# First attention stage: the layer norm of x split over two slots of VectorE and ScalarE, with the norm itself on GpSimd

### Which function is being tuned?

```python
def _layernorm(x, axis=-1, eps=1e-5):
    m = jnp.mean(x, axis=axis, keepdims=True)
    v = jnp.var(x, axis=axis, keepdims=True)
    return (x - m) / jnp.sqrt(v + eps)

x = L0_attn_x                                        # (8, 2048, 1024) f32
x = x + 0.5 * _L0_ffn_ref(_layernorm(x), ...)        # two layers: windowed attention (8 heads), then MLP
x = x + _L0_attn_ref(_layernorm(x), ...)             # linear attention, 16 heads
x = x + 0.5 * _L0_ffn_ref(_layernorm(x), ...)        # the two layers again
return x

# inside _L0_ffn_ref, each layer:
#   h = shift_token(x); q, k, v = split(h @ wqkv); l2norm and rotary of q, k
#   x = x + local_attention(q, k, v) @ wo            # window 512
#   x = x + (a * gelu(g)) @ w2 + b2                  # a, g = split(layer_norm(shift_token(x)) @ w1 + b1)
```

### Which lines change?

For the tiles whose norm runs within the first attention (t + 3, t = 0 to 12), VectorE does the first half of the statistics in the slot of head 3, the second half and the aggregation in that of head 4, and no longer computes the negated mean. ScalarE does the logarithm in the slot of head 4 and the exponential in that of head 5, and neither the bias nor the norm. GpSimd computes (x - mean) * rstd as one 128x1024 tensor_scalar in f32 behind its cast of tile t + 2. The norms of the first three tiles, ahead of the stage, stay as they were.

```diff
--- before.py
+++ after.py
@@ -162,7 +162,7 @@
 
 
 SEMS = """const cpp cmask b1z
-xio0 xio1 xio2 xr0 xr1 lnvar lnln lnrs lnnb lnout spill0 spill1 yout
+xio0 xio1 xio2 xr0 xr1 lnst lnvar lnln lnrs lnnb lnout spill0 spill1 yout
 wqkv wo qsr cst0 cst1 cst2 cst3 mkt a_xc a_cast a_xT a_xs a_q a_k a_v a_sq a_ssq a_ln a_rn a_c2 a_add a_mul a_qkT a_qk a_vc
 a_S a_mx a_ex a_pT a_at a_av a_avc a_rc a_nrm a_oT a_of a_wo res
 m_st m_sh0 m_sh1 m_sh2 m_sh3 m_var m_ln m_rs nrmA nrmB nT ln2d ln2a bnd w1_0 w1_1 w1_2 w1_3 w2 mm1 gelu h2 mm2 m_res b2in b2hi b2lo b2out
@@ -488,12 +488,19 @@
                 self.pool_mul(e, g + 1)
                 if t < NT - 2:
                     self.pool_cast(e, cl, t + 2)
+                if cl == 0 and t + 3 < NT:
+                    self.pool_ln0(e, t + 3)
             else:
 
                 e.wait_ge(s["a_v"], g + 1)
                 self.pool_w1(e, cl, 0, W1B)
         self.pool_norm(e, g0 + NT - 1)
         self.pool_nrm(e, cl, 0)
+
+    def pool_ln0(self, e, t):
+        s, b = self.sems, self.lnb[:, t % 4, :]
+        e.wait_ge(s["lnrs"], t + 1)
+        e.tensor_scalar(self.xt(t), self.xio[:, t % 3, :], b[:, 12:13], b[:, 16:17], ALU.subtract, ALU.mult).then_inc(s["lnout"], 1)
 
     def pool_cast(self, e, cl, t):
         s, g = self.sems, cl * NT + t
@@ -1062,6 +1069,19 @@
         e.wait_ge(self.sems[f"xio{t % 3}"], 16 * (t // 3 + 1))
         self.dve_stat1(e, t % 4, t, self.xio[:, t % 3, :], "lnvar", "lnout")
 
+    def dve_ln0_part(self, e, t, k):
+
+        s, b, x = self.sems, self.lnb[:, t % 4, :], self.xio[:, t % 3, :]
+        if k == 0:
+            e.wait_ge(s[f"xio{t % 3}"], 16 * (t // 3 + 1))
+            if t >= 4:
+                e.wait_ge(s["lnout"], t - 3)
+            e.bn_stats(b[:, 0:6], x[:, 0:512]).then_inc(s["lnst"], 1)
+        else:
+            self.chain(e, e.bn_stats(b[:, 6:12], x[:, 512:1024]))
+            e.wait_ge(s["lnst"], t - 2)
+            e.bn_aggr(b[:, 12:14], b[:, 0:12]).then_inc(s["lnvar"], 1)
+
     def dve_ln2(self, e, t):
         e.wait_ge(self.sems["l_res"], 2 * t + 2)
         self.dve_stat1(e, t % 4, NT + t, self.xt(t), "lnvar", "lnout")
@@ -1107,8 +1127,8 @@
                     self.dve_ssq(e, g + 1)
                 if h == 5 and t:
                     self.dve_res(e, g - 1, 0, self.bank[6])
-                if h == 3 and cl == 0 and t + 3 < NT:
-                    self.dve_ln0(e, t + 3)
+                if 3 <= h < 5 and cl == 0 and t + 3 < NT:
+                    self.dve_ln0_part(e, t + 3, h - 3)
                 if t == 3 and h in (0, 4, 6):
                     self.dve_early(e, cl, h)
                 if t == NT - 1 and h in (0, 1, 2, 6):
@@ -1439,12 +1459,22 @@
         e.activation(b[:, 16:17], b[:, 15:16], AF.Exp, scale=self.nhalf).then_inc(s[rs], 1)
         e.wait_ge(s[rs], n + 1)
         e.activation(b[:, 17:18], b[:, 14:15], AF.Identity, scale=b[:, 16:17]).then_inc(s[nb], 1)
-        e.wait_ge(s[nb], n + 1)
+
+        e.wait_ge(s[nb], n + 1 - (NT - 3 if nb == "lnnb" and n >= NT else 0))
 
     def act_ln0(self, e, t):
         b = self.lnb[:, t % 4, :]
         self.act_rs1(e, t % 4, t, ("lnvar", "lnln", "lnrs", "lnnb"))
         e.activation(self.xt(t), self.xio[:, t % 3, :], AF.Identity, bias=b[:, 17:18], scale=b[:, 16:17]).then_inc(self.sems["lnout"], 1)
+
+    def act_ln0_part(self, e, t, k):
+        s, b = self.sems, self.lnb[:, t % 4, :]
+        if k == 0:
+            e.wait_ge(s["lnvar"], t + 1)
+            e.activation(b[:, 15:16], b[:, 13:14], AF.Ln, bias=self.eps5).then_inc(s["lnln"], 1)
+        else:
+            e.wait_ge(s["lnln"], t + 1)
+            e.activation(b[:, 16:17], b[:, 15:16], AF.Exp, scale=self.nhalf).then_inc(s["lnrs"], 1)
 
     def act_ln2(self, e, t):
         s, b = self.sems, self.lnb[:, t % 4, :]
@@ -1487,8 +1517,8 @@
                     self.act_av(e, i - 1)
                 if h == 1 and t < NT - 1:
                     self.act_v(e, g + 1, self.bank[6])
-                if h == 4 and cl == 0 and t + 3 < NT:
-                    self.act_ln0(e, t + 3)
+                if 4 <= h < 6 and cl == 0 and t + 3 < NT:
+                    self.act_ln0_part(e, t + 3, h - 4)
                 if h == 5 and t < NT - 1:
                     self.act_qk(e, g + 1)
                 if h == 6 and t < NT - 2:
```

### What does the profiler show before the change?

The page is one execution under the profiler, slowest core; times in us unless marked ns, Lnnn a source line. Parts: engine busy times, 40 slices in busy tenths (PEclk is TensorE's granted clock), DMA queues, the critical chain, the costliest instruction groups (busy, mean ns, idle before and its releaser), DMA issues.

```text
span 3849.0 us, 61686 instructions; the slowest of 8 cores (3815.9 to 3849.0 us)
## 1 busy us (share of the span) xinstructions
PE 3337.9 (87%) x19909; PEld 1625.3 (42%) x20256; DVE 1746.5 (45%) x3423; ACT 1275.7 (33%) x2474; POOL 991.6 (26%) x1071
## 2 busy tenths in 40 slices
PE   2888699997896999987788979959999889689999
PEld 1444344443453444433444434524444345334444
DVE  2788422213885322233355558853222278732222
ACT  2666211113663211113343346621111166421110
POOL 3333332212333331101000123333212133333120
PEclk8898799998997999987888989979999899889999
DMA  5000591850002956713100210029456100289392
GB/s 98 27 25 10 56 117 17 76 75 1 2 2 23 127 50 79 88 47 47 17 20 17 63 43 2 2 25 133 42 55 79 18 2 2 23 86 90 54 140 77
DMA packets 413563, 188.17 MB, mean 49 GB/s; under 512 B 379414, under 2 KB 379670, under 8 KB 413260
## 3 DMA queue, kind: packets, MB, share of 16 engines
q0 software_dynamic: 394272, 137.63, 35.1%
q1 hardware_dynamic: 18988, 46.59, 3.7%
HBM read 304.77 MB, written 16.79 MB: 84 GB/s over the span
## 4 chain that ended last, share of the span: by engine, by line
PE 76%; DVE 7%; issue 6%; ACT 4%; POOL 3%; DMA 3%; SPq 1%; DVEq 0%; ACTq 0%; POOLq 0%
PE PS L845 30%; PE PS L834 16%; PE PS L718 9%; PE PS L759 3%; PE PS L988 2%; PE PS L785 2%; PE PS L747 2%; PE PS L1014 2%; PE PS L770 2%; PE PS L1002 2%; POOL a_qpb L527 1%; DVE a_at L1174 1%; DMA c_Q<-c_Q 1%; DMA m_w1b<-fw 1%; PE PS L707 1%
## 5 line engine op out<-in xcount | busy, mean ns | idle before, releaser
L845 PE MATMUL PS<-m_ln,m_w1b 128*128 128x512 bf16 x5392 | 1204.1, 382 | 24.0 <-DVE m_ln L1293 7.8
L845 PEld LDWEIGHTS PS<-m_ln,m_w1b 128*128 128x128 bf16 x5504 | 540.6, 98 | 681.6 <-issue 44.2
L1215 DVE SCALAR_TENSOR_TENSOR m_h<-PS,c_b1a,m_gbf 128x512 bf16<-128x512 f32 (+1 forms) x352 | 264.1, 750 | 870.6 <-ACT m_gbf L1577 870.6
L834 PE MATMUL PS<-m_w2b,m_h 128*128 128x512 bf16 (+1 forms) x2756 | 615.7, 379 | 3.6 <-issue 0.6
L1577 ACT ACTIVATE m_gbf<-PS,c_b1g 128x512 bf16<-128x512 f32 (+1 forms) x352 | 241.8, 687 | 971.9 <-PE PS L845 971.8
L573 POOL DMA_DIRECT2D m_w1b<-fw x352 | 310.2, 889 | 964.0 <-PE PS L845 961.8
L1540 ACT ACTIVATE a_ex<-PS,a_mx 128x640 bf16<-128x640 f32 (+4 forms) x512 | 373.2, 730 | 222.8 <-DVE a_mx L1166 179.9
L718 PE MATMUL PS<-a_wqkv,a_xs 128*128 128x512 bf16 x1473 | 390.9, 400 | 33.6 <-issue 10.1
L834 PEld LDWEIGHTS PS<-m_w2b,m_h 128*128 128x128 bf16 (+1 forms) x2816 | 266.2, 98 | 347.7 <-issue 44.1
L1166 DVE TENSOR_REDUCE a_mx<-PS 128x1 f32<-128x640 f32 (+4 forms) x512 | 375.3, 734 | 45.8 <-PE PS L750 35.7
L1174 DVE TENSOR_TENSOR a_at<-PS,c_maskf 128x640 bf16<-128x640 bf16 (+4 forms) x512 | 228.9, 447 | 220.2 <-PE PS L759 215.8
(11 more groups left out here) (156 smaller groups left out, 3257.0 us busy)
## 6 DMA issues: line engine op xcount, KB each, us to landing
m_w1b<-fw POOLq DMA_DIRECT2D x336, 256.0 KB, 7.2
m_w2b<-fw POOLq DMA_DIRECT2D x84, 256.0 KB, 14.4
a_wqkv<-fw_qkv POOLq DMA_DIRECT2D x32, 384.0 KB, 13.7
n_xio<-x SPq DMA_DIRECT2D x16, 512.0 KB, 3.6
x_xr<-x SPq DMA_DIRECT2D x16, 512.0 KB, 4.7
x2spill<-c_X SPq DMA_DIRECT2D x16, 512.0 KB, 2.7
x_xr<-x2spill SPq DMA_DIRECT2D x16, 512.0 KB, 5.2
y<-c_X SPq DMA_DIRECT2D x16, 512.0 KB, 6.3
```

Source lines behind the costliest of these rows:

```text
L834: i = e.matmul(reg, self.h2[0:kj, j, tt * 128:(tt + 1) * 128], self.w2b[0:kj, j, oh * 512:(oh + 1) * 512], start=(j == 0), stop=(j == NH - 1))
L845: i = e.matmul(reg, w[:, fc, :], self.ln2[:, fc, off:off + 512], start=(fc == 0), stop=(fc == NF - 1))
L1215: e.scalar_tensor_tensor(self.h2[0:wj, j, th * 512:(th + 1) * 512], self.pa[r % 3][0:wj, :], self.b1a_pp[0:wj, l * NH + j:l * NH + j + 1], ...
```

### What were the times without the change?

| | |
|---|---|
| time, three runs | 3848.35, 4057.44, 3848.93 us; median 3848.93 us |
| the profiled execution | 3850.74 us, span of its slowest core (core 2) 3849.0 us |
| spans of the eight cores | 3815.9 to 3849.0 us, granted TensorE clock 0.928 to 0.935 |
| busy TensorE (PE) / weight loads (PEld) | 3337.9 us (87%) / 1625.3 us (42%) |
| busy VectorE (DVE) | 1746.5 us (45%) |
| busy ScalarE (ACT) | 1275.7 us (33%) |
| busy GpSimd (POOL) | 991.6 us (26%) |
| chain that ended last | PE 76%, DVE 7%, issue 6%, ACT 4%, POOL 3%, DMA 3% |

### What was expected?

The prediction took a first-attention tile as bound by the head-by-head chain through TensorE, VectorE and ScalarE. Saving 2.0 us in each of 13 tiles, 26 us, with GpSimd's norm hidden, gave 3823 us, range 3808 to 3842.

### What happened to the run time?

New time over old: 0.9893, so faster.

The changed kernel takes 3806.78 us (median of 19 runs) against 3848.84 us: 42 us less by these medians and 41 by the ratio of 0.9893 (95% interval 0.9875 to 0.9911). The cores of the changed kernel also lie closer together: spans of 3792.5 to 3799.4 us, granted TensorE clock 0.942 to 0.944.

What follows compares the result with a forecast made beforehand.

Steps and rivals of the forecast that it cites:

- The size of a tile: First attention: a tile with a layer norm falls from 20.26 to about 18.3 us, 2.0 less; over 13 tiles 26 us.
- GpSimd's norm is hidden: First attention: the new norm, 2 x 2.15 = 4.3 us, fits GpSimd's 12.6 us idle gap, ending 4 us before the division.
- The feared slowing of VectorE: First attention: GpSimd's long operation holds VectorE back or ends late, costing 4.3 us a tile; 30 us slower, 3879 us.
- Two terms, 2.2 us on VectorE and 1.3 us on ScalarE: First attention, each norm tile: statistics delay head 3's mask 2.2 us, ScalarE's norm the next exponential 1.3; 0.9 and 0.1 remain.
- 38 us is the most that can be had: First attention only: a norm costs about 2.95 us a tile (20.26 against 17.31), over 13 tiles at most 38 us.

### Why was the prediction wrong, and where it was right?

The measured gain is 41 us (ratio 0.9893, 0.9875 to 0.9911), where 26 us were forecast. It has two independent causes. In the first attention 28 us went, which the forecast had: the norm is off ScalarE and the statistics no longer stand in one piece ahead of a mask. The rest went in stages that the change doesn't touch, which it had not: 16.5 us in the linear stretch (from the last gelu of the second MLP to the first exponential of the third attention) and 1.5 in the second attention, with the second MLP 2.8 us longer and the first 1.3 shorter. These parts are medians over the cores of one execution of each kernel, the ratio is over the slowest cores of many, so they add up to a little more than 41.

- **The size of a tile: right.** The forecast was 18.3 us for a tile of the first attention with a norm, measured 18.24 in 54 of 72 steady tiles (20.26 before). With 13 tiles it gave 26 us; the first attention became 28.1 us shorter (316.6 to 288.5).
- **GpSimd's norm is hidden: right.** It was priced at 4.3 us from its 512-wide operation and took 3.78. It ends 4.6 us before GpSimd's next division. The feared slowing of VectorE by it isn't there: VectorE's maxima next to it take 0.81 and 0.82 us as ever.
- **Two terms, 2.2 us on VectorE and 1.3 us on ScalarE, of which 2.0 us would be saved: the sum was right, the terms were not.** Where TensorE's clock stays at 2.4 GHz for a whole tile, moving the norm to GpSimd with the statistics left in one slot took a tile from 20.26 to 18.67 us: ScalarE's part was worth 1.6 us, where 1.2 were forecast (1.3 less 0.1 for its two tiny operations). Splitting the statistics on top of it brought 0.4 us (18.24), where the rest of the 2.0, some 0.8, was forecast. Splitting them with the norm left on ScalarE, which then comes one head later, brought nothing (20.28): TensorE's pause of 2.31 us at the statistics is gone, but it waits 1.86 us at another place, ahead of the projections of q, k and v. So the two parts don't add, and that 2.0 came out was luck in part.
- **The clock: not in the forecast, and it counts once the norm is gone.** Behind the pause the granted clock falls in most tiles of the kernel before (0.63 over 4.6 us, five transposes in 0.72 us and not 0.44). There it cost nothing, 20.27 us with such a fall and 20.26 without, because ScalarE's norm came at the same time in both. With the norm moved alone a tile with a fall took 19.54 us and one without 18.67, and 52 of 72 tiles had one or more; with both changes 18 of 72 had one (19.06 and 18.24). With the later norm on ScalarE falls cost most, 21.71 beside 20.28 us, as they reach the projections (four of their matmuls in 1.89 us and not 1.02). So the first attention lost 17.8 us with the norm moved alone, became 19.4 us longer with the split alone, and lost 28.1 with both.
- **"38 us is the most that can be had": this step failed.** It took for granted that a change confined to one stage has its whole effect in that stage, and gave the other stages no term. Putting the instructions of the later stages back where they stood, with 52, 13 and 102 waits that wait for nothing on ScalarE, VectorE and GpSimd, kept the first attention at 288 us and threw the linear stretch back from 611 us to between 627 and 633; that kernel has a ratio of 0.9929. The kernel before, with such waits alone that place its later instructions as in the change, kept its 317 us and got a linear stretch of 611 us and a ratio of 0.9951. So the main cause of the miss is instruction placement: by shifting where the later instructions of three engines stand, the change took 16.5 us off a stretch that it doesn't touch. That gain is an accident, and another edit ahead of it can take it away, as these waits did.

How placement reaches the time is shown in part. Shown: ScalarE starts operations 0.28 us late at one position in 128 of its program, and which operation that is follows the placement (the copy of the transposed k in the second step of the linear attention: 0.37 us behind its transposes on all cores where it stands at that position, 0.09 where it stands 52 places on). Shown: the work of the linear stretch is the same, and what differs is TensorE's granted clock (0.88 against 0.85, 505.7 against 517.4 us busy). Over 60 cores of eight kernels, a stretch of 607 to 618 us went with a clock of 0.87 to 0.89 and one of 631 to 636 us with 0.84 to 0.86. The link between the two is argued: TensorE pauses for 1.04 to 1.26 us in each step of the linear attention that was looked at, and for up to 5.5 us a second time in most of them, and small shifts of when the pauses fall can tip the clock. It fits that with 76 waits on ScalarE alone the same program had 608 us on one core and 636 on another. The Trainium skill, "TensorE: Matmul & The Clock Gate", Part 1, calls the gate's window free-running, so that a kernel's slow phase depends on where in it the work lands; this split between cores agrees with it, but no run here set that phase. Which late starts matter stays open. ScalarE's alone don't do it: with its 76 waits alone that copy was late on all eight cores, six of them took 631 to 636 us, and the kernel took 3849 and 3852 us, no less than before. A late start of 0.28 us was not tried by itself, without moving anything else. Late starts also fall within the first attention, where the change moves them too; that part of its 28 us was not separated, though tiles of 20.26 and 18.24 us that repeat on all cores leave it a small part.

### What carries over to other kernels?

Behind a pause of TensorE ask two things: how long it is, and whether the slower clock behind it lies on the path. Here the fall was free while ScalarE set the pace (20.27 against 20.26 us) and cost 0.9 us a tile once it didn't (19.54 against 18.67). Two things that cause pauses in one loop are not priced apart: removing one may only move the pause. Before a gain or a loss of half a per cent is put down to an edit, compare the stages that the edit doesn't touch; if they moved, put their instructions back in place with satisfied waits and time that. Where the same work takes 607 to 636 us by chance, as here, it may pay to shorten the pauses before tuning finely; no run here tried that.

### What did the runs show of the hardware?

- ScalarE loses about 0.28 us at one position in 128 of its instruction stream, the same in both kernels (a median of 0.32 us behind what it waited for, at most 0.04 at any other position), and VectorE loses 0.12 to 0.18 us in the same way. An instruction queue moved 1.02 MB in 124 packets of 8192 bytes, and behind about three quarters of the instructions at these positions and GpSimd's such a packet starts within 1.1 us. That the position is a boundary between two pieces is inferred from this. The Trainium skill, "Runtime: NRT & Kernel Launch", section "Instruction fetch mechanics", calls the cost of crossing a 16 KiB boundary mostly hidden; at the 8 KB pieces here the measured 0.28 us stands.
- Waits that wait for nothing, 217 on three engines, made a 3848 us kernel 0.5% faster (0.9951, 0.9929 to 0.9972); 76 of them on ScalarE alone did not (3849 and 3852 us).
- A pause doesn't always bring the clock down: behind a pause of 1.96 us at the same place, the granted clock of one tile was 1.00 and of the next 0.92, on the same core.
- GpSimd's tensor_scalar on 128x1024 f32 with f32 output took 3.78 us, less than two of its 128x512 operations with bf16 output at 2.15 us each.
